# Two edits: the small matmuls at the start, and the last reciprocal standard deviation

## The edit

The 24 small matmuls are dropped. In the last quarter (q = 3), ScalarE first runs a one-element Sqrt after the first chunk's sum (`y2_ev3_0`) is there; after the statistics row it takes sqrt(v + eps) instead of the pair Ln and Exp, and VectorE takes the reciprocal of it. Quarters 0 to 2 stay as they were.

```diff
-            @block.tensor
-            def _(t):
-                S.wait(t, "consts_done")
-                for _i in range(24):
-                    ins = t.matmul(ps_b[0:1, 0:8], ones_bf[:, 0:1],
-                                   id_bf[:, 0:8], start=True, stop=True)
-                    S.fence(t, ins, PE)
...
+                if q < 3:
...
+                else:
+                    @block.scalar
+                    def _(s, q=q):
+                        S.wait(s, f"y2_ev{q}_0")
+                        ins = s.activation(out=fb_sr[0:1, 0:1], in_=eps1[:, 0:1],
+                                           func=AF.Sqrt)
+                        S.fence(s, ins, SC)
+                        S.wait(s, f"st_ev{q}")
+                        ins = s.activation(out=s2_row[:], in_=v2_row[:],
+                                           func=AF.Sqrt, bias=eps1[:, 0:1])
+                        S.rbfence(s, ins, SC, f"sd2_ev{q}",
+                                  lambda rd, s=s: s.copy(out=fb_sr[:], in_=rd),
+                                  [s2_row[0:1, 384:512]])
+
+                    @block.vector
+                    def _(v, q=q):
+                        S.wait(v, f"sd2_ev{q}")
+                        with nc.allow_low_precision(reason="bf16 rstd row"):
+                            ins = v.reciprocal(out=r2_row[:], in_=s2_row[:])
+                        S.rbfence(v, ins, VE, f"rs2_ev{q}",
+                                  lambda rd, v=v: v.tensor_copy(out=fb_vr[:], in_=rd),
+                                  [r2_row[0:1, 384:512]])
```

More of the change, by code:

```diff
@@ L933, in _ @@
                               [v2_row[0:1, 384:512], m2_row[0:1, 384:512]])
[L935 to L946, removed]
+                if q < 3:
+                    @block.scalar
+                    def _(s, q=q):
+                        S.wait(s, f"st_ev{q}")
+                        ins = s.activation(out=s2_row[:], in_=v2_row[:], func=AF.Ln,
+                                           bias=eps1[:, 0:1])
+                        S.inc(ins, SC, f"ln2l{q}")
+                        s.wait_ge(S.sems[SC], S.cnt[SC])
+                        ins = s.activation(out=r2_row[:], in_=s2_row[:], func=AF.Exp,
+                                           scale=-0.5)
+                        S.rbfence(s, ins, SC, f"rs2_ev{q}",
+                                  lambda rd, s=s: s.copy(out=fb_sr[:], in_=rd),
+                                  [r2_row[0:1, 384:512]])
+                else:
+                    @block.scalar
+                    def _(s, q=q):
+                        S.wait(s, f"y2_ev{q}_0")
+                        ins = s.activation(out=fb_sr[0:1, 0:1], in_=eps1[:, 0:1],
+                                           func=AF.Sqrt)
+                        S.fence(s, ins, SC)
+                        S.wait(s, f"st_ev{q}")
+                        ins = s.activation(out=s2_row[:], in_=v2_row[:],
+                                           func=AF.Sqrt, bias=eps1[:, 0:1])
+                        S.rbfence(s, ins, SC, f"sd2_ev{q}",
+                                  lambda rd, s=s: s.copy(out=fb_sr[:], in_=rd),
+                                  [s2_row[0:1, 384:512]])
[6 more added lines that the diff above has]
+                                  lambda rd, v=v: v.tensor_copy(out=fb_vr[:], in_=rd),
+                                  [r2_row[0:1, 384:512]])
```

## The computation

```python
def _layernorm(x, axis=-1, eps=1e-5):
    m = jnp.mean(x, axis=axis, keepdims=True)
    v = jnp.var(x, axis=axis, keepdims=True)
    return (x - m) / jnp.sqrt(v + eps)
...
# x is (8, 2048, 1024); _L0_attn_ref is a linear recurrence over the sequence with
# k, v, r and output projections, _L0_ffn_ref a router with the best 2 of 8 experts
x = _layernorm(x + _L0_attn_ref(x, L0_attn_Wk, L0_attn_Wv, L0_attn_Wr, L0_attn_Wo, L0_attn_time_decay, L0_attn_time_first), axis=-1)
x = _layernorm(x + _L0_ffn_ref(x, L0_ffn_W_experts, L0_ffn_b_experts, L0_ffn_W_router, L0_ffn_b_router), axis=-1)
```

## Where the time went without the edit

| what | before |
|---|---|
| median of 2 timed runs | 953.92 us (940.11 and 967.73) |
| profiled execution, its own time | 940.72 us |
| span of its slowest core (the 8 cores: 932.6 to 939.2) | 939.2 us |
| TensorE matmul busy | 772.2 us, 82% |
| VectorE busy | 383.7 us, 41% |
| ScalarE busy | 157.5 us, 17% |
| the 24 small matmuls of line 331 | 5.71 to 13.12 us |
| mean granted TensorE clock, 6 to 14 us and 14 to 24 us | 1.00 and 0.89 of full speed |
| mean granted TensorE clock, 36 to 48 us and 48 to 60 us | 0.59 and 1.00 |
| last line of VectorE (the last normalised chunk) | 935.44 us, 0.69 us long |

### Profiler output for the unedited kernel

One profiled execution on the slowest core, in us unless ns is written; L12 is line 12 of the kernel. 1 busy time (PEld: TensorE's weight loads), 2 busy tenths in 40 slices (PEclk: granted clock), 3 DMA queues, 4 the chain that ended last, 5 costly groups with the idle time before them and its releaser, 6 DMA issues.

```text
span 939.2 us, 9032 instructions; the slowest of 8 cores (932.6 to 939.2 us)
## 1 busy us (share of the span) xinstructions
PE 772.2 (82%) x3368; PEld 328.5 (35%) x3368; DVE 383.7 (41%) x654; ACT 157.5 (17%) x181; POOL 28.1 (3%) x44
## 2 busy tenths in 40 slices
PE   3599999989982431449999988999979999799990
PEld 1144444434430000014444433444434444244430
DVE  2257667774355642452212332251422334133234
ACT  1033433330005249630000002000020000200002
POOL 2100020001100000000000000000000000000000
PEclk9699999989997555559999999999999999799985
DMA  9950094117899999982345414665226672084402
GB/s 203 163 82 1 1 120 40 12 12 107 117 113 112 112 112 121 114 257 90 111 158 179 133 47 141 217 181 178 90 79 201 225 213 90 1 264 131 143 1 89
DMA packets 62074, 111.77 MB, mean 119 GB/s; under 512 B 13384, under 2 KB 21576, under 8 KB 61520
## 3 DMA queue, kind: packets, MB, share of 16 engines
q0 software_dynamic: 21728, 31.49, 28.0%
q1 hardware_dynamic: 38000, 75.51, 25.3%
q10 hardware_dynamic: 2304, 4.20, 1.4%
HBM read 134.29 MB, written 25.17 MB: 170 GB/s over the span
## 4 chain that ended last, share of the span: by engine, by line
PE 75%; DVE 7%; issue 6%; ACT 6%; DMA 5%; DVEq 0%; POOL 0%; ACTq 0%; POOLq 0%
PE ps_f L1060 48%; PE ps_a L322 7%; PE ps_b L322 7%; DMA xbf<-xT 4%; PE ps_a L509 2%; PE ps_b L509 2%; PE ps_f L875 2%; DVE x1f L636 1%; DVE x1bf L643 1%; PE ps_a L313 1%; ACT L854 1%; ACT L753 1%; PE ps_a L546 1%; PE ps_b L313 1%; PE ps_b L549 1%
## 5 line engine op out<-in xcount | busy, mean ns | idle before, releaser
L1060 PE MATMUL ps_f<-xe,wsl 128*128 128x512 bf16 x2048 | 449.8, 383 | 21.4 <-DVE fb_vr L932 9.4
L1060 PEld LDWEIGHTS ps_f<-xe,wsl 128*128 128x128 bf16 x2048 | 201.2, 99 | 269.8 <-issue 34.1
L1043 DVE TENSOR_TENSOR xe<-x1bf,wb_all 128x512 bf16<-128x512 bf16 x256 | 88.5, 418 | 220.3 <-PE ps_f L1060 220.3
L938 ACT ACT_TABLE_LOAD x4 | 5.1, 1283 | 484.8 <-DVE fb_vr L932 484.8
L1163 DVE TENSOR_TENSOR y2bf<-ps_f,x1bf 128x512 bf16<-128x512 f32 x32 | 21.9, 685 | 60.2 <-PE ps_f L1152 60.2
L661 PE MATMUL ps_b<-x1bf,wrt_sb 128*8 128x512 bf16 x32 | 16.2, 608 | 29.1 <-DVE x1bf L643 29.1
L388 DVE TENSOR_TENSOR kv_f<-k_f,v_f 128x2048 f32<-128x2048 f32 x8 | 18.3, 2292 | 45.0 <-ACT posd L375 45.0
L509 PE MATMUL ps_a<-attn_in,wkb 128*128 128x512 bf16 x128 | 30.9, 403 | 5.0 <-ACT r_f L381 3.6
L884 DVE CAST wb_all<-ps_f 128x512 bf16<-128x512 f32 x32 | 19.5, 681 | 25.3 <-PE ps_f L875 25.3
L992 DVE TENSOR_TENSOR outr<-otmp,rb2s 128x512 f32<-128x512 bf16 x32 | 22.1, 692 | 17.6 <-DMA out<-outr 13.5
L322 PE MATMUL ps_a<-xbf,wvb 128*128 128x512 bf16 x128 | 28.3, 379 | 0.0
(11 more groups left out here) (142 smaller groups left out, 579.2 us busy)
## 6 DMA issues: line engine op xcount, KB each, us to landing
wsl<-wec SPq DMA_DIRECT2D x32, 2048.0 KB, 10.0
wec<-we POOLq DMA_DIRECT2D x8, 2048.0 KB, 56.7
xb_bf<-xT POOLq DMA_DIRECT2D x8, 512.0 KB, 9.2
out<-outr ACTq DMA_DIRECT2D x16, 256.0 KB, 3.8
out<-outr SPq DMA_DIRECT2D x16, 256.0 KB, 5.9
k_f<-xT SPq DMA_DIRECT2D x2, 1024.0 KB, 9.5
kv_f<-xT SPq DMA_DIRECT2D x2, 1024.0 KB, 11.0
xbf<-xT POOLq DMA_DIRECT2D x2, 1024.0 KB, 18.5
```

Source lines behind the costliest of these rows:

```text
L1043: ins = v.tensor_tensor(out=xe[:, (xb * DC + dc) * TQ:(xb * DC + dc + 1) * TQ], in0=x1bf[:, dc * T + q * TQ: dc * T + q * TQ + TQ], in1=wb ...
L1060: ins = t.matmul(ps_f[oc][:, :], lhsT, xe[:, (xb * DC + dc) * TQ:(xb * DC + dc + 1) * TQ], start=(e == 0 and dc == 0), stop=False)
```

## Expected

Start bound by input loads (change counts zero), end by a serial chain: 0.72 + 0.63 + reciprocal 2.8 + 0.55, about 4.7 us against 3.37, 1.3 us longer; counted from 940.72 and 940.11 us, prediction 942 us, range 937 to 947 us.

## Measured

New time over old: 1.0019, so close to no change.

| | before | changed |
|---|---|---|
| median of all timed runs | 942.26 us (36 runs) | 943.85 us (38 runs) |
| median of the runs that the ratio counts | 941.63 us (27 runs) | 943.27 us (28 runs) |
| profiled execution, span of its slowest core | 939.2 us | 942.5 us |
| tail: start of the mean row to start of the first normalised chunk | 9.58 us | 11.24 us |
| start of the mean row, mean over 8 cores (lowest to highest) | 913.7 us (910.3 to 916.9) | 913.3 us (909.2 to 918.5) |

The ratio is 1.0019 with a 95% interval of 1.0011 to 1.0027: 1.8 us slower, small and real. Some executions of either kernel are disturbed and take 964 us or more, one of the first two runs of before (967.73 us) among them, and the ratio leaves these out.

A forecast was written before the change was run, and what follows sets the result against it.

The forecast's parts named there:

- The small matmuls count for nothing: Kernel start: dropping the 24 matmuls gains zero, because TensorE's second projection group waits 5.94 us for an input transfer anyway.
- The tail is serial and sets the end: Kernel end: statistics row, reciprocal standard deviation, broadcast, eight normalisations and stores run in series, with nothing else beside them.
- The table load leaves the chain: Kernel end: the dummy Sqrt loads ScalarE's table during eviction of the last expert's sums, taking 1.28 us off the chain.
- The length of the reciprocal decides the sign: End chain: 1.90 us plus the reciprocal against 3.37 us; at an estimated 2.8 us it is 1.3 us longer.
- a reciprocal that streams like a plain operation: Rival at the end chain: reciprocal takes 0.68 us, kernel ends 0.8 us sooner, near 940 us; chance one in three.
- Sqrt on ScalarE: First term of the new end chain, the square root on the statistics row, 0.72 us.
- readback and hop to VectorE: End chain, between Sqrt and reciprocal: result readback and passing to the next engine, 0.63 us as after Exp before.
- readback and hop to TensorE: End chain, between VectorE's reciprocal and TensorE's broadcast: readback and one more hop between engines, about 0.55 us.
- The base of the sum: Whole-kernel time before the change: counted from the lower pair, profiled 940.72 us and timed 940.11 us, not 967.73 us.

## Afterwards

### Why the prediction was right in its mechanism and wrong in its base and one size

The change made the kernel 1.8 us slower (ratio 1.0019, 1.0011 to 1.0027). The main cause is the reciprocal of 3.34 us that now stands in the serial chain at the end: it outweighs the table load of 1.28 us and the Exp of 0.63 us that left it, and the chain from the mean row (the last normalisation's first row) to the first normalised chunk is 1.66 us longer. The forecast saw this chain. The step that failed is the base to which it was added, one execution of 940.72 us, so that the stated 942 us was no slower than before itself (a median of 942.26 us over all runs); and the reciprocal was put at 2.8 us.

**The small matmuls count for nothing: held.** The forecast was that their removal vanishes in the waits for input. Two runs show it. With 72 of them instead of 24 the first projection began at 28.7 us instead of 15.3 us (means over the cores), yet its matmuls on the fourth and last part of the input still waited for that part until 39.4 us (39.6 us before), and the kernel took 0.9992 (0.9980 to 1.0004) of the time before. With the 24 removed and nothing else changed it took 0.9988 (0.9971 to 1.0005). One pair of runs seemed to say otherwise: with the small matmuls kept and only the new tail, the ratio was 1.0004 (0.9995 to 1.0013), against 1.0019 for the whole change. Averaged over both tails the removal comes to 1.0001. Averaged over all 8 cores instead of read from the slowest, the runs agree: the new tail alone made the kernel 1.7 us longer (1.1 to 2.3), and the removal alone made it 0.3 us shorter (0.8 shorter to 0.3 longer). Why the slowest core disagreed is not explained, nor is the 1.3 us (0.7 to 2.0) by which the mean over the cores fell with 72 small matmuls.

**The tail is serial and sets the end: held.** Between the mean row and the first normalised chunk nothing else runs. That stretch was 9.58 us before and 11.24 us after on all 8 cores; with the reciprocal run four times it was 21.57 us and the kernel took 1.0123 (1.0107 to 1.0138) of before, 11.6 us (10.1 to 13.0) for the 11.99 us by which the stretch was longer than before.

**The table load leaves the chain: held.** The forecast took its 1.28 us off. With the old Ln and Exp kept, the load made early and the small matmuls left out, the stretch fell from 9.58 to 8.30 us, 1.28 us. The Trainium skill, page "ScalarE: Activation LUTs", section "What ACT_TABLE_LOAD costs", puts a switch at 1283 ns plus 1380 ns of drain, 2.66 us in all. The measurement decides: the load itself agrees, the drain does not show in this chain, neither in the trace (the load ran from 919.82 us and Ln began at 921.12 us) nor in the 1.28 us that its removal gave.

**The length of the reciprocal decides the sign: held, with the term mis-sized.** The forecast took 5 ns per element from a reciprocal of 8 elements (203 ns) and made 2.8 us of it; unrounded, its own working gives 5.4 ns and 2.9 us. It took 3.34 us, against 0.68 us for a plain product of the same row, so (3.34 - 0.16) / 512 = 6.2 ns per element behind the fixed part. At 8 elements most of the 203 ns is fixed cost, and an error of 9 ns there is one of 0.6 us at 512. The one chance in three for a reciprocal that streams like a plain operation was too much: the short row already stood 33 ns above a plain one of the same size.

| term, us | forecast | measured |
|---|---|---|
| Sqrt on ScalarE | 0.72 | 0.72 |
| readback and hop to VectorE | 0.63 | 0.49 |
| reciprocal | 2.8 | 3.34 |
| readback and hop to TensorE | 0.55 | 0.46 |
| in sum, against 3.37 before | 4.7 | 5.01 |

The lengthening was forecast at 1.3 us and is 1.64 us. With the plain product in place of the reciprocal (a kernel that leaves out the last scale) the stretch was 8.58 us, 2.66 us shorter, which is the whole difference between the two instructions.

**The base of the sum: failed.** The forecast added 1.3 us to the one profiled execution, 940.72 us, and stated 942 us. By the medians of the runs that the ratio counts, 941.63 us before and 943.27 us after, the miss is 1.3 us, 0.9 us of it in the base and 0.3 us in the tail. The stated range, 937 to 947 us, holds the result, but cores that scatter by 9 us move one execution of before between 938.6 and 943.9 us, more than the change is worth. So the direction was lost: the sum said 1.3 us slower, while the stated 942 us lies 0.3 us below 942.26 us, the median of before over all 36 runs (0.4 us above 941.63 us, too little for the measured interval), and 1.2% below the 953.92 us given as its median, which was the mean of 940.11 and 967.73 us. No such gain was there. The forecast should have stated its ratio, about 1.0014, which lies inside the measured interval, instead of leaving it in the difference of two figures.

### What to carry to other kernels

Before an operation is moved from ScalarE to VectorE on a serial chain, price it at its real length: a table load of 1.28 us was hidden, but a 512-element reciprocal on one partition cost 3.34 us where Exp had cost 0.63 us. The load can be hidden alone, by a one-element call of the same function ahead of the wait, and everything else left as it is. A change of 1 to 2 us in a kernel whose cores scatter by 9 us is read from a stretch that repeats on every core, then from the mean over the cores (which showed 1.7 us here where the ratio of the slowest cores showed 1.0004), and confirmed by enlarging the suspected cost until the total shows it.

### What the runs showed that was not expected

- VectorE's reciprocal of 1x512 f32 to bf16 takes 3.34 us, five times a product of the same shape (0.68 us); on 128x8 it takes 0.20 us, so the small form hides it.
- Small matmuls left TensorE's speed where it was. Behind 72 matmuls of 8 columns in a row, each waited for, from 5.7 to 28.3 us, the full-size matmuls still came 0.43 us apart (512 columns at 1.2 GHz) until 34.6 us on the slowest core, though the record of the granted clock said 1.00 from 28 to 34 us. In the changed kernel that record says 1.00 from 0 to 14 us, before the first matmul, and 0.83 from 14 to 24 us. So in these traces a 1.00 early in the span doesn't show full speed, and the distance between matmuls is the better witness. It can be read from the weight loads of that run (slowest core; start us, us):

```profile
33.30 0.15 PEld L313 LDWEIGHTS ps_a<-xbf,wkb 128*128 128x128 bf16 x1 [0.28 <-issue]
33.73 0.15 PEld L313 LDWEIGHTS ps_a<-xbf,wkb 128*128 128x128 bf16 x1 [0.28 <-issue]
34.16 0.15 PEld L313 LDWEIGHTS ps_a<-xbf,wkb 128*128 128x128 bf16 x1 [0.28 <-issue]
```
